# One-core decoder block: the end of delta attention by token tiles, the second mixture's head with fewer and paced identity products, the first weight fold with its biases as a column

### What does this kernel compute?

```python
# layer 1: cross attention on ctx (8 x 1601 x 256); q and k share one affine map
proj = lambda x: (x @ W1.T + b1) @ W2.T + b2
x = x + softmax(proj(ln(x)) @ proj(ctx).T / 16 + mask) @ ctx
# layer 2: delta attention, 16 heads of 16
q, k, v = silu(conv4(ln(x) @ W.T))          # for each of Wq, Wk, Wv
q, k = q / max(|q|, 1e-6), k / max(|k|, 1e-6)
for t in range(64):                         # per batch and head
    v_new = (v[t] - k[t] @ S) * beta[t]
    S = S + outer(k[t], v_new)
    o[t] = (q[t] / 4) @ S
x = x + (o * rsqrt(mean(o * o) + 1e-6) * o_norm_w) @ Wo.T
# layer 3: mixture of 16 experts, top 8 weighted, and one shared expert
# layer 4: cross attention on the first keys of ctx; layer 5: self attention
# layer 6: mixture of 8 experts (256 -> 1024 -> 256), each token goes to its best one
e = argmax(ln(x) @ Wr.T + br)
x = x + relu(ln(x) @ W1[e].T + b1[e]) @ W2[e].T + b2[e]
```

### What was edited?

- Loads: the columns of biases and the two first weights are loaded ahead of x; the query, key and value weights of the second layer get a load of their own.
- First fold: the bias is the 257th column of the operand, so the bias products ride in the folds; the constant of the row term is made once instead of for each tile. Eight identity products run before the weights are there.
- End of delta attention: the second half of U is taken by ScalarE and VectorE, the outputs are squared, normed, turned, projected and added by single tiles. The query's norm is now taken in a guard under the root (floor) instead of two factors. The third layer's norm takes the first three tiles ahead of the fourth, and its high and low parts go by halves.
- First mixture, last expert: its down weight is split before its hidden values.
- Head of the second mixture: the 18 identity products behind the gates become four pairs, three of them behind router steps, the 14 behind the ranks become 4, and the 10 ahead of the norm 14; the bias products stand ahead of the gather, the turned one-hot is copied by ScalarE, and the wait for the row of positions moves behind the first block's first half.
- End: the output is added and stored in two halves.

```diff
+            sp.dma_start(cols[:, 0:NCOLS], cols_in).then_inc(ld_cols, 16)
+            sp.dma_start(W[:, W2T], w_small[:, W2T]).then_inc(ld_w, 16)
+            sp.dma_start(W1B[:, :, 0:D], w_small[:, W1N]).then_inc(ld_w, 16)
             sp.dma_start(X[:], x_in).then_inc(ld_x, 16)
-            sp.dma_start(W[:, 0:2], w_small[:, 0:2]).then_inc(ld_w, 16)
-            sp.dma_start(cols[:, 0:NCOLS], cols_in).then_inc(ld_w, 16)
...
-            sp.wait_ge(xa_done, stages)
-            sp.dma_start(out, X[:]).then_inc(stored, 16)
-            sp.wait_ge(stored, 16)
+            if stages > 5:
+                for k in range(2):
+                    sp.wait_ge(xa_done, stages + k)
+                    sp.dma_start(out[:, 2 * k:2 * k + 2], X[:, 2 * k:2 * k + 2]).then_inc(stored, 16)
+                sp.wait_ge(stored, 32)
...
-                    turned_u(slice(0, P), k)
-                for k in range(2):
-                    act.wait_ge(o_ready, k + 1)
-                    act.activation(OSQ[:, 2 * k:2 * k + 2].rearrange("p i c -> p (i c)"), ps[:, 2 + k],
-                                   ACT.Square).then_inc(o_sq, 1)
-                for k in range(2):
-                    act.wait_ge(os_v, k + 1)
-                    act.activation(os[:, 2 * k:2 * k + 2], os[:, 2 * k:2 * k + 2], ACT.Sqrt, bias=eps6[:],
-                                   scale=1.0 / HD).then_inc(os_a, 1)
-                act.wait_ge(ot_ready, 1)
-                act.activation(OTr[:, 0], ps[:, 4], ACT.Copy, scale=cols[:, C_ON:C_ON + 1]).then_inc(ot_taken, 1)
+                act.wait_ge(ut_ready, 3)
+                turned_u(slice(0, P), 0)
+                def squared(i):
+                    act.wait_ge(o_ready, i + 1)
+                    act.activation(OSQ[:, i], ps[:, 2 + i, 0:D], ACT.Square).then_inc(o_sq, 1)
+                def rooted(i):
+                    act.wait_ge(os_v, i + 1)
+                    act.activation(os[:, i], os[:, i], ACT.Sqrt).then_inc(os_a, 1)
+                def turned_output(i):
+                    act.wait_ge(ot_ready, i + 1)
+                    act.activation(OTr[:, :, P * i:P * (i + 1)],
+                                   ps[:, 6 + i % 2, 0:D].rearrange("p (c q) -> p c q", c=DC), ACT.Copy,
+                                   scale=cols[:, C_ON:C_ON + 1]).then_inc(ot_taken, 1)
+                squared(0)
+                rooted(0)
+                if stages > 2:
+                    act.wait_ge(ld_wg[0], 16)
+                    act.activation(WG_H[0], WG[0], ACT.Copy).then_inc(wg_high, 1)
+                squared(1)
+                rooted(1)
+                squared(2)
+                turned_output(0)
+                rooted(2)
+                squared(3)
+                turned_output(1)
+                rooted(3)
+                turned_output(2)
+                turned_output(3)
...
+                    last_one = isinstance(e, int) and e == E0
+                    if last_one:
+                        act.wait_ge(d_ready, 2 * e + 1)
+                        high_down(r, loaded)
...
+                act.wait_ge(gt_ready, 4)
+                act.activation(ohT, ps[0:E1, 5], ACT.Copy).then_inc(small_a, 1)
...
-                chain(dve.tensor_scalar(qscale, qn, 1e-6, None, ALU.max))
-                chain(dve.reciprocal(qscale, qscale))
-                chain(dve.tensor_scalar(qscale, qscale, HD ** -0.5, None, ALU.mult))
-                chain(dve.tensor_tensor(qs2, qscale, qscale, ALU.mult))
-                def by_head(v, k):
-                    return v[:, 2 * k:2 * k + 2].rearrange("p i (h m) -> p (i h) m", m=HD)
-                def flat(v, k):
-                    return v[:, 2 * k:2 * k + 2].rearrange("p i h -> p (i h)")
-                for k in range(2):
-                    dve.wait_ge(o_sq, k + 1)
-                    chain(dve.reduce_sum(flat(os, k), by_head(OSQ, k), axis=AX.X))
-                    dve.tensor_tensor(flat(os, k), flat(os, k), flat(qs2, k), ALU.mult).then_inc(os_v, 1)
-                for k in range(2):
-                    dve.wait_ge(os_a, k + 1)
-                    chain(dve.reciprocal(flat(os, k), flat(os, k)))
-                    chain(dve.tensor_tensor(flat(os, k), flat(os, k), flat(qscale, k), ALU.mult))
-                    raw_o = ps[:, 2 + k].rearrange("p (h m) -> p h m", m=HD)
-                    dve.tensor_tensor(by_head(ON1, k), raw_o, bcast(flat(os, k), [P, 2 * H, HD]),
+                chain(dve.tensor_scalar(qguard, qn, 1e-6, None, ALU.max))
+                chain(dve.scalar_tensor_tensor(floor, qguard, 1e-6 * HD, qguard, ALU.mult, ALU.mult))
+                dve.wait_ge(ut_ready, 4)
+                dve.tensor_copy(UT.rearrange("p i (h m) -> p m i h", m=HD)[:, 8:16],
+                                ps[:, 1].rearrange("p (m i h) -> p m i h", m=8, i=NT)).then_inc(dl_v, 1)
+                def heads(v):
+                    return v.rearrange("p (h m) -> p h m", m=HD)
+                for i in range(NT):
+                    dve.wait_ge(o_sq, i + 1)
+                    chain(dve.reduce_sum(os[:, i], heads(OSQ[:, i]), axis=AX.X))
+                    dve.scalar_tensor_tensor(os[:, i], os[:, i], 1.0 / HD, floor[:, i], ALU.mult,
+                                             ALU.add).then_inc(os_v, 1)
+                    dve.wait_ge(os_a, i + 1)
+                    chain(dve.reciprocal(os[:, i], os[:, i]))
+                    dve.tensor_tensor(heads(ON1[:, i]), heads(ps[:, 2 + i, 0:D]), bcast(os[:, i], [P, H, HD]),
                                       ALU.mult).then_inc(on1_ready, 1)
-                dve.wait_ge(ot_ready, 2)
-                dve.tensor_scalar(OTr[:, 1], ps[:, 5], cols[:, C_ON:C_ON + 1], None, ALU.mult).then_inc(ot_taken, 1)
                 for i in range(NT):
                     dve.wait_ge(ap_ready, 9 + i)
-                    chain(dve.tensor_tensor(X[:, i], ps[:, i, 0:D], X[:, i], ALU.add))
+                    chain(dve.tensor_tensor(X[:, i], ps[:, 2 + i, D:2 * D], X[:, i], ALU.add))
                     statistics(i)
+                    if i == LASTT - 1:
+                        aggregate(0, LASTT)
                 dve.sem_inc(xa_done, 1)
             if stages > 2:
-                norm(2)
-                dve.wait_ge(x_high, 1)
-                dve.tensor_tensor(XT_L, XT[:], XT_H.bitcast(F32), ALU.subtract).then_inc(x_low, 1)
+                aggregate(LASTT, NT)
+                normalize_tiles(parts_to(2), 0, LASTT)
+                normalize_tiles(parts_to(2) + 1, LASTT, NT)
+                turned_norm(2)
...
-                dve.wait_ge(gt_ready, 4)
-                chain(dve.tensor_copy(ohT, ps[0:E1, 5]))
-                dve.sem_inc(route_done, 1)
                 chain(dve.tensor_tensor(ended, bcast_mid(oend, [P, OVER, E1]), order, ALU.is_le))
                 chain(dve.reduce_sum(oexp, ended, axis=AX.X))
                 chain(dve.tensor_scalar(oexp, oexp, float(E1 - 1), None, ALU.min))
                 dve.tensor_copy(further[:], oexp[0:1]).then_inc(further_ready, 1)
                 dve.wait_ge(gt_ready, 5)
-                dve.tensor_copy(posrow, ps[:, 5]).then_inc(ps_ready, 1)
+                dve.tensor_copy(posrow, ps[:, 3]).then_inc(ps_ready, 1)
...
+            keep_warm(STARTED)
             pe.wait_ge(ld_w, 32)
+            pe.wait_ge(pj_a, 1)
             for m in range(DC):
                 for c in range(DC):
-                    pe.matmul(ps[:, m, 0:D], w_of(W2T, c, m), W[:, W1N, c], start=(c == 0), stop=(c == DC - 1))
-            for m in range(DC):
-                for c in range(DC):
-                    last = pe.matmul(ps[:, 4, m:m + 1], w_of(W2T, c, m), cols[:, C_B1 + c:C_B1 + c + 1],
-                                     start=(c == 0), stop=(c == DC - 1))
+                    last = pe.matmul(ps[:, m, 0:D + 1], w_of(W2T, c, m), W1B[:, c], start=(c == 0), stop=(c == DC - 1))
             last.then_inc(pj_ready, 1)
             norm(0, wait=False)
-            pe.wait_ge(pj_a, 1)
-            pe.wait_ge(pj_v, 1)
-            for m in range(DC):
-                for c in range(DC):
-                    last = pe.matmul(ps[:, 2 + m, 0:D], W21[:, c, P * m:P * (m + 1)], W21[:, c],
-                                     start=(c == 0), stop=(c == DC - 1))
-            last.then_inc(pj_ready, 1)
+            pe.wait_ge(pj_a, 2)
             pe.wait_ge(pj_v, 2)
             for m in range(DC):
                 for c in range(DC):
-                    last = pe.matmul(ps[:, 5, m:m + 1], W21[:, c, P * m:P * (m + 1)], gcol[:, c:c + 1],
+                    last = pe.matmul(ps[:, 2 + m, 0:D + 1], W21[:, c, P * m:P * (m + 1)], W21[:, c],
                                      start=(c == 0), stop=(c == DC - 1))
             last.then_inc(pj_ready, 1)
             pe.wait_ge(ln_xt, 2)
-            pe.wait_ge(pj_a, 2)
+            pe.wait_ge(pj_a, 3)
             pe.wait_ge(pj_v, 4)
             for m in range(DC):
                 for c in range(DC):
```

(154 more changed lines are left out.)

75 lines of the change are left out of this document (44 added, 31 removed).

### What did one profiled run look like?

The page is one execution under the profiler, slowest core; times in us unless marked ns, Lnnn a source line. Parts: engine busy times, 40 slices in busy tenths (PEclk is TensorE's granted clock), DMA queues, the critical chain, the costliest instruction groups (busy, mean ns, idle before and its releaser), DMA issues.

```text
span 604.1 us, 10536 instructions
## 1 busy us (share of the span) xinstructions
PE 552.1 (91%) x3992; PEld 444.1 (74%) x3992; DVE 351.2 (58%) x728; ACT 255.8 (42%) x476; POOL 125.9 (21%) x159
## 2 busy tenths in 40 slices
PE   5999999399989899999999989998989899999996
PEld 4646654276779788888888874666845688999996
DVE  3353337888862754455445567332267656877875
ACT  3242337656521455455544543321153523455551
POOL 3000000568730334355444500000020000000000
PEclk9999999799996899999999999999999998999998
DMA  8979714100101012332233205967000001777760
GB/s 325 435 307 392 318 79 109 36 1 2 54 2 54 0 54 87 104 103 67 91 104 104 69 1 217 425 277 320 1 1 1 1 1 28 258 249 243 267 208 36
DMA packets 16130, 81.96 MB, mean 136 GB/s; under 512 B 5976, under 2 KB 5984, under 8 KB 11488
## 3 DMA queue, kind: packets, MB, share of 16 engines
q1 hardware_dynamic: 16096, 81.49, 36.5%
HBM read 79.88 MB, written 1.61 MB: 135 GB/s over the span
## 4 chain that ended last, share of the span: by engine, by line
PE 54%; issue 18%; DVE 12%; POOL 9%; ACT 4%; DMA 2%; POOLq 0%; SPq 0%; ACTq 0%; DVEq 0%
PE ps L1620 7%; PE ps L1665 7%; PE ps L2055 6%; PE ps L2067 5%; PE ps L1860 4%; POOL WD_L L591 3%; PE ps L1776 3%; POOL WG_L L587 3%; PE ps L1910 2%; PE ps L1805 2%; PE ps L1649 2%; PE ps L2043 2%; PE ps L2033 2%; DVE extra L1194 1%; ACT big L700 1%
## 5 line engine op out<-in xcount | busy, mean ns | idle before, releaser
L1273 DVE TENSOR_TENSOR big<-ps,big 128x512 f32<-128x512 f32 x34 | 22.3, 688 | 67.6 <-ACT big L872 67.6
L587 POOL TENSOR_TENSOR WG_L<-big,WG_H 128x1024 fp32r<-128x1024 f32 x17 | 40.8, 2398 | 82.7 <-ACT WG_H L859 82.7
L1860 PE MATMUL ps<-XT_H,WG_H 128*128 128x512 f32 x136 | 54.7, 402 | 3.3 <-POOL WG_L L587 2.6
L1860 PE MATMUL ps<-XT_L,WG_H 128*128 128x512 f32 x136 | 53.6, 394 | 0.0
L1860 PE MATMUL ps<-XT_H,WG_L 128*128 128x512 f32 x136 | 53.5, 393 | 0.0
L1776 PE MATMUL ps<-big,ident 128*128 128x128 f32 x240 | 38.9, 305 | 14.9 <-POOL big L569 14.7
L1665 PE MATMUL ps<-CTX_N,big 128*64 128x256 f32 (+1 forms) x416 | 46.9, 381 | 4.8 <-ACT big L704 4.8
L1776 PEld LDWEIGHTS ps<-big,ident 128*128 128x128 f32 x240 | 32.0, 199 | 24.5 <-POOL big L569 21.6
L1620 PE MATMUL ps<-CTX_T,big 128*64 128x512 f32 (+1 forms) x256 | 45.2, 501 | 1.0 <-ACT big L894 1.0
L1665 PEld LDWEIGHTS ps<-CTX_N,big 128*64 128x64 f32 (+1 forms) x416 | 34.5, 137 | 14.4 <-issue 5.9
L2055 PE MATMUL ps<-big,CTX_T 128*128 128x128 f32 x352 | 42.7, 281 | 0.8 <-DVE big L1467 0.8
(11 more groups left out here) (312 smaller groups left out, 1233.6 us busy)
## 6 DMA issues: line engine op xcount, KB each, us to landing
CTX_T<-in_w_ffn SPq DMA_DIRECT2D x22, 1024.0 KB, 5.1
CTX_N<-in_ctx_n SPq DMA_DIRECT2D x5, 3328.0 KB, 12.5
CTX_T<-in_ctx_t SPq DMA_DIRECT2D x5, 3202.0 KB, 13.4
big<-in_w_ffn SPq DMA_DIRECT2D x17, 512.0 KB, 3.6
big<-in_w_ffn SPq DMA_DIRECT2D x17, 256.0 KB, 2.7
CTX_N<-in_ctx_n SPq DMA_DIRECT2D x1, 2048.0 KB, 10.1
W<-in_w_small SPq DMA_DIRECT2D x1, 2048.0 KB
CTX_N<-in_ctx_n SPq DMA_DIRECT2D x1, 1280.0 KB, 12.5
```

What stands on the lines that cost most here:

```text
L587: pool.tensor_tensor(WG_L[r], WG[r], WG_H[r].bitcast(F32), ALU.subtract).then_inc(wg_low, 1)
L1273: dve.tensor_tensor(G[:, m], ps[:, 2 * m + 1], G[:, m], ALU.mult).then_inc(h0_done, 1)
L1860: last = pe.matmul(dst, w, x, start=(k == 0), stop=(k == len(terms) - 1))
```

### What were the times without the change?

| | before |
|---|---|
| median of 3 runs | 606.44 us (606.15 to 611.26) |
| the profiled execution | 605.78 us |
| its span in the profile | 604.1 us |
| TensorE (PE) busy | 552.1 us, 91% |
| VectorE (DVE) busy | 351.2 us, 58% |
| ScalarE (ACT) busy | 255.8 us, 42% |
| GpSimd (POOL) busy | 125.9 us, 21% |
| WD_L on POOL, low part of a down weight | 17 times, mean 1495 ns |
| chain that ended last, by engine | PE 54%, issue 18%, DVE 12%, POOL 9%, ACT 4%, DMA 2% |

### What was expected?

It took four stretches where TensorE waits at the end of short chains to be on the path. Gains 2.6 + 5.2 + 5.0 + 1.0 + 0.8 = 14.6 turn 606.4 into 591.8 us; taken as 592.0, range 587.5 to 598.5.

### What happened to the run time?

Change in run time: -2.7%.

The changed kernel takes 592.53 us (median of 4 runs, 591.37 to 594.47) against 608.41 us of the kernel before (606.15 to 611.26). The ratio is 0.9733, with a 95% interval of 0.9691 to 0.9776. The profiled execution took 593.49 us, its span is 591.8 us. Executions of one kernel scatter by 0.5% (the changed kernel, four runs) to 1.3% (the kernel before, thirteen runs), and the profiled execution of before (605.78 us) lies at the low end of its own, so the two spans differ by only 12.3 us where the medians differ by 15.9. Ratios leave out a run that took over 1.5% more than the fastest of its kernel.

A forecast was written before the change was run, and what follows sets the result against it.

The forecast's parts named there:

- Delta attention's end by tiles: End of delta attention: working by single tiles has the normed tiles ready at about 199.2 us, 5.2 us earlier.
- the overlap that the forecast named: Delta attention's end: squaring, root and turning of the first three tiles hide behind later tiles' products; 5.2 us.
- The second mixture's head: Last mixture's head: pacing identity products, and moving bias products and the copy of the positions off the chain, save 5.0 us.
- pacing the identity products: Last mixture's head: 4.12 us of identity products end about 2.6 us after the router's choice; pacing gives some 2.4 us.
- taking the bias products and the copy of the positions off the path: Last mixture's head: bias products (1.92) move into the shadow of VectorE's slot arithmetic; the copy (0.70) leaves the chain.
- The forecast's warning: Gather and first block: fewer identity products may leave TensorE at its lower clock, giving some microseconds back.
- The start: Start of the kernel: removed bias products and an earlier first fold save 2.6 us in all.
- the removed bias products: Start: removing the first bias product stretch (0.80) and six sixteenths of the second (1.30) gives 2.1 us.
- half a microsecond more: Start: the first fold starts earlier but then waits for the norm of x; about 0.5 us more.
- The last expert of the first mixture: Last expert: its earlier split of the down weight (a WD_L takes 1.5 us) is worth about 1 us.
- The end: Kernel's end: output in halves hides one addition of 0.70 us, about 0.8 with its store.
- the sum of 14.6: Whole kernel: the five gains sum to 14.6 us, so 606.4 becomes 591.8 us.

### Why was the prediction right, and which step failed?

The forecast was 592.0 us and the time is 592.53.

The main cause is the order of work in two places, the end of delta attention and the head of the second mixture. In the two profiled executions the first gave 6.57 us and the second 3.65 + 0.89 = 4.54, of the 12.30 by which the spans differ. With the first put back alone the kernel took 602.71 us, with the second put back alone 601.08. The ratio to the kernel before rose from 0.9733 to 0.9869 and to 0.9873.

**Delta attention's end by tiles.** The forecast put the normed tiles of the third norm 5.2 us earlier, because the squaring, root and turning of three tiles hide behind the products of the later ones. In the two profiles the first gate product of the first mixture comes 6.57 us earlier, counted from the recurrence's last sum. With the pairs of tiles put back it came 6.35 us later again (31.92 against 25.57 us). With pairs of tiles but the few identity products of the change (products of the identity with itself that only keep TensorE working) it took 32.32 us, so leaving them out is not what saved the time. Over the five traces that have the new end, the normed tiles are ready 21.9 to 23.7 us after the last sum, on average 23.0; over the three with pairs 28.2 to 28.6, on average 28.4. That is 5.4 us, close to the forecast, with a part of about 1.7 that depends on the granted clock.

Part of that agreement is luck. In the two profiles the normed tiles gained 6.53 us: the outputs began 1.38 us sooner after the last sum, took 1.03 less, and the normed tiles came 4.12 sooner behind their end (8.52 against 12.64 us). Only the 4.12 is the overlap that the forecast named, and it had put that at 5.2. The earlier start comes with the copy of the second half of U (an operand of the output products), now shared by ScalarE and VectorE, and with fewer identity products ahead of it. The forecast had no term for either, and no run puts that copy back alone.

The first gate's products gained nothing further. They ran at the full clock from the start (a mean of 1.00 over 5.4 us, 0.69 before), but then TensorE waited for VectorE's product of the first hidden values:

```profile
208.37 0.50 PE L1922 MATMUL ps<-XT_H,WG_H 128*128 128x512 f32 x1 [1.77 <-DVE big L1326]
```

The high part of the gate weights of the fourth expert was begun at 221.28 us instead of 228.43, 7.15 earlier, where the first gate product was 7.24 earlier: what the upper clock had won was gone.

**The second mixture's head.** The forecast had 2.4 us from pacing the identity products (tying them to the router's steps) and 2.6 from taking the bias products and the copy of the positions off the path, 5.0 in all. From the last norm to the first block it took 19.79 us before, and 14.66 in two traces of the new head in which the clock did not fall: 5.13. The two events, before and in one of those two (x loaded first, else as changed):

```profile
485.36 1.38 DVE L1007 TENSOR_SCALAR XN<-X,mv,std 128x256 f32<-128x256 f32 x4
...
505.15 5.39 PE L2055 MATMUL ps<-big,CTX_T 128*128 128x128 f32 x32 [0.78 <-DVE big L1467]
```

```profile
478.21 1.38 DVE L1055 TENSOR_SCALAR XN<-X,mv,std 128x256 f32<-128x256 f32 x4
...
492.87 3.80 PE L2121 MATMUL ps<-big,CTX_T 128*128 128x128 f32 x32
```

With pacing alone it took 17.73, with the order alone 16.88: 2.06 and 2.91, one execution each. One reading of the forecast was wrong: the copy of the positions (0.70) left the way to the first block, but VectorE makes the weights' low parts (2.29) behind it, and through them it is on the chain to that block's second half. To that second half it took 24.94 us before and 18.87 in the two traces, 6.07 less; 0.94 of that is the first block's own time, which before ran at a granted clock of 0.68. The forecast's warning that fewer identity products may leave TensorE at its lower clock came true in the profiled execution, where the gather took 2.87 instead of 2.14 us and the products of the positions 1.72 instead of 1.10, so that only 3.65 of the 5.13 appeared. But many identity products do not rule it out: with the old head put back the clock fell to half over those very products, and the stretch took 23.05 us. Whether they make a fall rarer is not shown.

**The start: the step that failed.** The forecast gave 2.6 us: 2.1 from the removed bias products, and half a microsecond more because the first fold of the weights starts earlier, though it then waits for the norm of x. The first part was right (0.80 us gone, and 3.47 became 2.13: 2.14), but the second had the wrong sign: only 0.53 us came out, so in place of 0.5 more there were 1.6 less. Behind the columns and two weights, x took 6.3 us from issue to landing instead of 3.9, and VectorE's statistics began at 8.51 us instead of 4.71 (before, then after):

```profile
X<-in_x SPq DMA_DIRECT2D x1, 512.0 KB, 3.9
4.71 1.41 DVE L985 BATCH_NORM_STATS2 stats<-X 128x6 f32<-128x256 f32 x4 [4.71 <-DMA X<-in_x]
...
X<-in_x SPq DMA_DIRECT2D x1, 512.0 KB, 6.3
8.51 1.41 DVE L1033 BATCH_NORM_STATS2 stats<-X 128x6 f32<-128x256 f32 x4 [8.51 <-DMA X<-in_x]
```

The second fold then waited for the norm of x. With x loaded first and nothing else changed, the first context tile was turned at 18.70 us instead of 21.26. The Trainium skill's page "DMA: Bandwidth & Descriptors", section "Queues, rings and completion order", says that a DMA engine takes the descriptors of a ring in their order; the later landing of x agrees with that.

**The last expert of the first mixture.** Forecast 1.0 for splitting its down weight earlier, measured 0.7 there (the whole stretch from the first gate product to the fourth layer's norm gave 1.18). TensorE's last down products began 2.86 us after the last silu started instead of 3.90, so 1.04 were won there. But VectorE's first addition of the shared expert came 4.32 us after it instead of 5.00, since VectorE still had to add the four tiles of the expert before (1.65 us), which had been hidden by the wait.

**The end.** Forecast 0.8 for adding and storing the output in two halves, measured 0.72 from the first addition.

**What the sum left out.** The fourth layer took 1.69 us more in the profiled execution. Its first scores ran at a mean granted clock of 0.87 where the kernel before had 1.00. The change alone does not bring this: of the seven traces of kernels with changed parts, four have 79.9 us for that layer, like the kernel before, and three 81.6. The forecast also had no term for the kernel before being slower in most of its runs (median 608.41) than in its profiled one (605.78). That the sum of 14.6 came so near the medians' 15.9 is therefore in part luck: in the profiled pair it was 12.3, with the start 2.1 and the fourth layer 1.7 short and delta attention's end 1.4 over. Where in the span the other runs of before lose their time was not traced.

### What carries over to other kernels?

Order the first loads by the head of the longest chain, not by which product comes first on TensorE: 2.5 us lay in one moved line in the traces, though the times (593.22 against 592.53 us) do not show it. Products that only fill a wait should be tied to the steps that they wait for; 18 of them in one go held back the work behind by 2.1 us. Independent small products belong into the shadow of another engine's chain; here that gave 2.9 us, together with a copy moved to ScalarE and a wait moved back. When the work at the end of a stage is cut so that each of four tiles goes on alone, count on the last tile's own chain (8.5 us here, where the pairs took 12.6) plus what engines that work in order still owe to the tile before.

### What did the runs show of the hardware?

The same instructions met different clocks. In four traces with the whole new head of the second mixture the stretch from the last norm to the first block took 14.66, 14.66, 16.14 and 20.14 us. In the last, that of the kernel with pairs of tiles, TensorE had been busy for 3.92 of 4.70 us at a granted clock of 1.00 in the stretch ahead, and then ran at the lower of its two levels (1.2 GHz) until the first block:

```profile
485.30:490.00 4.70, 3.92 (x35) 3.68 (x35) 2.04 (x5) 2.78 (x3) 0.00 (x0) 1.00 0.00 0
490.00:494.00 4.00, 4.00 (x26) 4.00 (x25) 2.37 (x7) 0.56 (x1) 0.00 (x0) 0.64 0.00 0
494.00:498.00 4.00, 4.00 (x17) 3.36 (x17) 3.04 (x15) 0.59 (x1) 0.00 (x0) 0.50 0.00 0
498.00:501.00 3.00, 3.00 (x8) 1.95 (x7) 2.21 (x9) 0.00 (x0) 0.00 (x0) 0.50 0.03 5
```

From 490 us on PE counts as busy throughout. The end of delta attention is alike: in the 9.4 us over the last output products and the small transposes the mean granted clock was 0.64 in two traces of the same code, where the stretch took 25.6 us, and 0.50 in three, where it took 27.2 to 27.3 us. The Trainium skill's page "TensorE: Matmul & The Clock Gate", section "What's actually happening", says that the window over which activity is watched runs freely and does not start with the kernel, so that one kernel meets the change at different places; the traces agree with that, though they don't prove it. A single profile can therefore be off by 1.7 to 5.5 us in one such stretch, as much as the parts of this change are worth, and a stretch is best compared between traces in which the granted clock is the same.
